# A recommender tower on one core: five middle tables picked in groups between the units of the second pass, three gathered by GpSimd

### What does this kernel compute?

```python
e = jnp.stack([tbl_0[ids[:, 0]], ..., tbl_31[ids[:, 31]]], axis=1)   # (2048, 32, 64)
s = jnp.sum(e, axis=-1)                                              # (2048, 32)
z = s[:, ROW] * s[:, COL]                                            # 496 pairs
h = jnp.concatenate([z, dense_ctx], axis=1)                          # 512
h = jnp.maximum(h @ W_top1 + b_top1, 0.0)                            # 512
h = jnp.maximum(h @ W_top2 + b_top2, 0.0)                            # 256
y = h @ W_top3                                                       # 1
# rows: small 1000 or 1250, middle 12500 (8 tables), large 125000 (3 tables)
```

### Which lines change?

- Five middle tables are still streamed and picked; three (their ids then stand with the large ones) are gathered by GpSimd: 96 indirect DMAs instead of 48. Rows of the four tables that only the second pass needs land in memory that is free by then.
- Two streamed tables still have their half rows added by the DMA; the other three come whole, as two halves of their rows, each summed by its own reduction.
- The mask of a middle table's low part is gone, with its TensorE products and ScalarE evictions: VectorE compares a row of 0 to 97 with the low part and multiplies, in place in PSUM, and the instruction's accumulator writes the sum.
- A middle pick is of one table and one group of 512 samples. Those of group 0 come before the second pass; those of groups 1 to 3 stand between the units of the second pass, as do ten of the twenty one-hots.
- All 16 small picks stand before the first pass. VectorE sums all middle tables before it takes the first middle pick.
- The first two bf16 parts of the row sums are read as the upper halves of float32 values, so that no cast is needed.
- GpSimd's gathers of the last four tables go by groups; group 1 waits for the third group of early inputs, groups 2 and 3 for the last row sum of a middle table.
- The transposes of the second pass use one bank, layer 2's second tile is split around the second of them, and layer 3 of all groups but two comes in the last group.

```diff
+NMID = 5
+NFIRST = 2
+HOT_RING = 10
+ADDED = (0, 1)
+NSLOT = 5
+SLOTS_OF = ((0,), (1,), (2, 3), (4, 0), (1, 2))
...
+GATHERED = LARGE + MIDDLE[NMID:]
+NSMALL, NBIG = len(SMALL), len(GATHERED)
 NSTREAM = NSMALL + NMID
-ORDER = SMALL + LARGE + MIDDLE
+ORDER = SMALL + GATHERED[:NFIRST] + MIDDLE[:NMID] + GATHERED[NFIRST:]
...
+def hots_beside(g, m):
+    n = HOT_RING
+    u = g * MT1 + m
+    return [j for j in range(n) if 1 + j * (MT1 * GROUPS - 4) // n == u]
+def late_hot(g, m):
+    j = HOT_RING + g * NMID + m
+    return [j] if g < GROUPS - 2 else []
+TAKES_BESIDE = ((0, 1), (2, 3), (4,), ())
...
+        q_sb = sb("q_sb", [P, 2 * NSTREAM + QM], F32)
+        lom = sb("lom", [P, TILES, NMID], F32)
+        iota = q_sb[:, 2 * NSTREAM:2 * NSTREAM + QM]
...
+        wide = sb("wide", [P, SCOLS_PAD], F32)
+        wrest = sb("wrest", [P, SCOLS_PAD], F32)
+        wlast = sb("wlast", [P, SCOLS_PAD], BF16)
+        msums = sb("msums", [P, NMID, QM], F32)
+        mrest = sb("mrest", [P, NMID, QM], F32)
+        mlast = sb("mlast", [P, NMID, QM], BF16)
+        def upper(x):
+            return x.bitcast(BF16).rearrange("p (c h) -> p c h", h=2)[:, :, 1]
+        parts = [upper(wide[:, :]), upper(wrest[:, :]), wlast[:, :]]
+        mparts = [[upper(msums[:, r, :]), upper(mrest[:, r, :]), mlast[:, r, :]] for r in range(NMID)]
...
+        rows = sb("rows", [P, NFIRST, TILES, D], F32)
+        hotm = sb("hotm", [P, HOT_RING, GB], BF16)
...
+        n_last = (NBIG - NFIRST) * GT * D
+        rows_a, rows_b = feat_rows[:, 0:n_last], prods[:, 0:n_last]
+        assert n_last <= min(BATCH // 2, GT * SCOLS)
+        n_h2 = GROUPS * MT2 * GB
+        rows_last = [x.rearrange("p (f t d) -> p f t d", f=NBIG - NFIRST, t=GT) for x in [rows_a, rows_b] + [
+            slots[:, :, :].rearrange("p s c -> p (s c)")[:, n_h2 + g * n_last:n_h2 + (g + 1) * n_last]
+            for g in range(GROUPS - 2)]]
...
+            for k in ADDED:
+                sp.dma_start(slots[:, SLOTS_OF[k][0], :], mids[k][:, 0, :]).then_inc(d_mid[k][0], 16)
+            sp.dma_start(dense_sb[:, :, :], dense).then_inc(d_dense, 16)
+            sp.dma_start(b1_sb[:, :], b1).then_inc(d_vec, 16)
+            sp.dma_start(b2_sb[:, :], b2).then_inc(d_vec, 16)
+            sp.dma_start(w3_sb[:, :], w3).then_inc(d_vec, 16)
+            sp.dma_start(w1_sb[:, :, :], w1).then_inc(d_w1, 16)
+            sp.dma_start(w2_sb[:, :, :], w2).then_inc(d_w2, 16)
+            def mid_half(k, i):
+                sp.dma_start(slots[:, SLOTS_OF[k][i], :], mids[k][:, i, :]).then_inc(d_mid[k][i], 16)
+            mid_half(2, 0)
+            mid_half(2, 1)
+            sp.wait_ge(featT_done, len(FEAT_BANKS))
+            mid_half(3, 0)
+            sp.wait_ge(mid_summed, pieces(0) + 1)
+            mid_half(3, 1)
+            sp.wait_ge(mid_summed, pieces(1) + 1)
+            mid_half(4, 0)
+            sp.wait_ge(mid_summed, pieces(2) + 1)
+            mid_half(4, 1)
...
             def add_half_rows(k):
-                i = k % NSLOT
-                pool.wait_ge(d_half[i], 16 * (k // NSLOT + 1))
-                pool.dma_start(slots[:, i, :], mids[k][:, 1, :], accum_op=ALU.add,
-                               max_dma_last_dim=2 * SLOT).then_inc(d_sum[i], 16)
-            for f in (0, 1):
-                for t in range(TILES // 2):
-                    gather(f, t)
-            for t in range(TILES // 2, TILES // 2 + GT):
-                gather(0, t)
-            add_half_rows(0)
-            add_half_rows(1)
+                pool.wait_ge(d_mid[k][0], 16)
+                pool.dma_start(slots[:, SLOTS_OF[k][0], :], mids[k][:, 1, :], accum_op=ALU.add,
+                               max_dma_last_dim=2 * SLOT).then_inc(d_added[k], 16)
+            def first_rows(g, t0, t1):
+                for t in range(g * GT + t0, g * GT + t1):
+                    for f in range(NFIRST):
+                        gather(f, t)
+            for g in range(GROUPS):
+                first_rows(g, 0, GT)
+                if g == 1:
+                    for k in ADDED:
+                        add_half_rows(k)
             pool.wait_ge(picked, SMALL_PICKS)
-            add_half_rows(2)
-            for t in range(TILES // 2 + GT, TILES):
-                gather(0, t)
-            for t in range(TILES // 2, TILES):
-                gather(1, t)
-            add_half_rows(3)
-            for t in range(TILES):
-                gather(2, t)
-                if t == 5:
-                    add_half_rows(4)
-                if t == 11:
-                    add_half_rows(5)
-            for k in range(6, NMID):
-                add_half_rows(k)
+            for g in range(GROUPS):
+                if g == 1:
+                    pool.wait_ge(zE_ready, 2)
+                if g == 2:
+                    pool.wait_ge(mid_summed, pieces(NMID))
+                for f in range(NFIRST, NBIG):
+                    for t in range(g * GT, (g + 1) * GT):
+                        gather(f, t)
...
-            def mid_hot(k, i):
-                if k >= 2 and i == 0:
-                    act.wait_ge(taken, mid_picks(k - 1))
-                if i < GROUPS:
-                    indicator(hotm[:, k % 2, i * GB:(i + 1) * GB], GB)
-                else:
-                    indicator(maskm[:, k % 2, (i - GROUPS) * GT:(i - GROUPS + 1) * GT, :], GT * QM, GT)
+            def mid_hot(j):
+                if j >= HOT_RING:
+                    act.wait_ge(picked, SMALL_PICKS + j - HOT_RING + 1)
+                indicator(hotm[:, j % HOT_RING, :], GB)
...
             act.wait_ge(d_vec, 48)
+            act.wait_ge(taken, SMALL_PICKS)
...
             def split_small():
...
+                for half in (0, 1):
+                    for ab in (0, 1):
+                        last = v.tensor_copy(halves(wide, half, 2)[ab], halves(sums, half, 1)[ab])
+                link(last)
+                link(v.tensor_tensor(wrest[:, :], wide[:, :], parts[0], ALU.subtract))
+                v.tensor_tensor(wlast[:, :], wrest[:, :], parts[1], ALU.subtract).then_inc(parts_ready, 1)
...
-            def mid_sums(k):
-                ms = msums[:, :]
-                dve.wait_ge(d_sum[k % NSLOT], 16 * (k // NSLOT + 1))
-                v.reduce_sum(ms, slots[:, k % NSLOT, :].rearrange("p (r d) -> p r d", d=DH),
-                             axis=AX.X).then_inc(mid_summed, 1)
-                dve.wait_ge(mid_summed, k + 1)
-                if k >= 2:
-                    dve.wait_ge(picked, mid_picks(k - 1))
-                mrest = rest[:, 0:QM]
-                link(v.tensor_copy(mparts[:, k % 2, 0, :], ms))
-                link(v.tensor_tensor(mrest, ms, mparts[:, k % 2, 0, :], ALU.subtract))
-                link(v.tensor_copy(mparts[:, k % 2, 1, :], mrest))
-                v.tensor_tensor(mparts[:, k % 2, 2, :], mrest, mparts[:, k % 2, 1, :],
-                                ALU.subtract).then_inc(mparts_ready, 1)
-            def mid_product(k, g):
-                n = mid_picks(k) + g
-                tt = slice(g * GT, (g + 1) * GT)
+            def mid_sum(k, i):
+                r = slots[:, SLOTS_OF[k][i], :]
+                if k in ADDED:
+                    dve.wait_ge(d_added[k], 16)
+                    v.reduce_sum(msums[:, k, :], r.rearrange("p (r d) -> p r d", d=DH), axis=AX.X).then_inc(mid_summed, 1)
+                else:
+                    dve.wait_ge(d_mid[k][i], 16)
+                    v.reduce_sum(msums[:, k, i * QM // 2:(i + 1) * QM // 2], r.rearrange("p (r d) -> p r d", d=D),
+                                 axis=AX.X).then_inc(mid_summed, 1)
+                if i + 1 < len(SLOTS_OF[k]):
+                    return
+                dve.wait_ge(mid_summed, pieces(k + 1))
+                link(v.tensor_tensor(mrest[:, k, :], msums[:, k, :], mparts[k][0], ALU.subtract))
+                v.tensor_tensor(mlast[:, k, :], mrest[:, k, :], mparts[k][1], ALU.subtract).then_inc(mparts_ready, 1)
+            def mid_take(j):
+                g, k = divmod(j, NMID)
+                n = SMALL_PICKS + j
                 dve.wait_ge(picked, n + 1)
-                v.tensor_tensor(prodm[:, tt, :], psL[:, n % 2, 0:GT * QM].rearrange("p (t q) -> p t q", t=GT),
-                                maskm[:, k % 2, tt, :], ALU.mult).then_inc(taken, 1)
-            def mid_take(k):
-                dve.wait_ge(hot_done, mid_hots(k + 1))
-                for g in range(GROUPS):
-                    mid_product(k, g)
-                dve.wait_ge(taken, mid_picks(k + 1))
-                link(v.reduce_sum(s[:, :, MID0 + k:MID0 + k + 1], prodm, axis=AX.X))
-            def last_take():
-                k = NMID - 1
-                dve.wait_ge(hot_done, mid_hots(k + 1))
-                for g in range(GROUPS):
-                    mid_product(k, g)
-                    dve.wait_ge(taken, mid_picks(k) + g + 1)
-                    tt = slice(g * GT, (g + 1) * GT)
-                    link(v.reduce_sum(s[:, tt, FIELDS - 1:FIELDS], prodm[:, tt, :], axis=AX.X))
```

(238 more changed lines are left out.)

127 lines of the change are left out of this document (41 added, 86 removed).

### What does the profiler show before the change?

The page is one execution under the profiler, slowest core; times in us unless marked ns, Lnnn a source line. Parts: engine busy times, 40 slices in busy tenths (PEclk is TensorE's granted clock), DMA queues, the critical chain, the costliest instruction groups (busy, mean ns, idle before and its releaser), DMA issues.

```text
span 234.0 us, 3631 instructions
## 1 busy us (share of the span) xinstructions
PE 187.0 (80%) x1484; PEld 110.6 (47%) x1484; DVE 135.0 (58%) x227; ACT 98.4 (42%) x188; POOL 59.1 (25%) x64
## 2 busy tenths in 40 slices
PE   0296989859999019999955486856999999999995
PEld 0142247634674015565535265556545645655543
DVE  1799955770489136949597997979462220341210
ACT  2299956664437104474631560611333224242221
POOL 1777762000047787774202000000000000000000
PEclk9999558985999956999995965557799999999998
DMA  6999999998029969999999950000000000000000
GB/s 170 415 400 404 373 404 334 316 242 178 4 24 211 353 161 215 345 231 344 231 341 215 217 120 0 1 0 3 0 0 1 0 0 3 0 0 0 0 3 1
DMA packets 6978, 36.63 MB, mean 157 GB/s; under 512 B 1905, under 2 KB 2033, under 8 KB 5297
## 3 DMA queue, kind: packets, MB, share of 16 engines
q0 software_dynamic: 3712, 14.42, 29.5%
q1 hardware_dynamic: 3024, 21.28, 23.2%
q10 hardware_dynamic: 224, 0.69, 1.0%
HBM read 36.38 MB, written 0.01 MB: 155 GB/s over the span
## 4 chain that ended last, share of the span: by engine, by line
PE 56%; DVE 30%; POOL 5%; issue 4%; DMA 3%; ACT 1%; SPq 0%; DVEq 0%; ACTq 0%
PE psH L800 23%; PE psH L809 12%; DVE msums L531 6%; DVE sums L649 6%; PE psL L759 5%; PE psL L745 5%; POOL rows L306 5%; DVE s L556 4%; DVE prods L548 4%; PE psL L820 3%; PE psZ L777 3%; DMA q_sb<-in_qconst 2%; PE psD L715 1%; PE psD L726 1%; DVE s L573 1%
## 5 line engine op out<-in xcount | busy, mean ns | idle before, releaser
L800 PE MATMUL psH<-zT,w_sb 128*128 128x512 f32 x128 | 64.0, 637 | 0.0
L306 POOL DMA_INDIRECT rows<-in_big,ids_sb x48 | 47.5, 990 | 18.7 <-issue 14.3
L759 PE MATMUL psL<-mparts,hotm 128*128 128x98 bf16 x384 | 25.5, 235 | 16.3 <-DVE prods L548 16.3
L800 PEld LDWEIGHTS psH<-zT,w_sb 128*128 128x128 f32 x128 | 25.0, 204 | 24.7 <-issue 22.4
L642 DVE TENSOR_TENSOR lot<-psH,lot 128x512 f32<-128x512 f32 x16 | 11.0, 690 | 37.8 <-PE psH L800 37.8
L759 PEld LDWEIGHTS psL<-mparts,hotm 128*128 128x128 bf16 x384 | 23.3, 114 | 19.1 <-DVE prods L548 17.9
L809 PE MATMUL psH<-lot,w_sb 128*128 128x512 f32 x64 | 28.6, 592 | 0.0
L531 DVE TENSOR_REDUCE msums<-slots 128x98 f32<-128x3136 f32 x8 | 27.3, 3416 | 0.2
L364 ACT ACTIVATE maskm<-psD 128x392 bf16<-128x392 f32 x32 | 13.7, 500 | 26.6 <-PE psD L731 26.6
L548 DVE TENSOR_TENSOR prods<-psL,maskm 128x392 f32<-128x392 f32 x32 | 17.3, 562 | 12.2 <-PE psL L759 12.2
L316 POOL DMA_DIRECT2D slots<-in_mid x8 | 10.5, 1307 | 47.4 <-PE psL L745 30.0
(11 more groups left out here) (61 smaller groups left out, 207.7 us busy)
## 6 DMA issues: line engine op xcount, KB each, us to landing
slots<-in_mid SPq DMA_DIRECT2D x8, 1568.0 KB, 18.0
slots<-in_mid POOLq DMA_DIRECT2D x8, 1568.0 KB, 18.8
lot<-in_small SPq DMA_DIRECT2D x4, 1568.0 KB, 14.8
w_sb<-in_w SPq DMA_DIRECT2D x1, 1024.0 KB, 24.7
rows<-in_big,ids_sb POOLq DMA_INDIRECT x48, 6.2
w_sb<-in_w SPq DMA_DIRECT2D x1, 512.0 KB, 9.1
hotc_sb<-in_hotc ACTq DMA_DIRECT2D x1, 456.0 KB, 5.5
ids_sb<-in_ids SPq DMA_DIRECT2D x1, 256.0 KB, 5.2
```

The source lines that it names most:

```text
L306: pool.indirect_dma_start(out=rows[:, f, t, :], out_offset=None, in_=big[f], in_offset=bass.IndirectOffsetOnAxis(ap=ids_sb[:, t, NSTREAM + ...
L759: last = t_.matmul(psL[:, n % 2, t * QM:(t + 1) * QM], hotm[:, k % 2, c:c + P], mparts[:, k % 2, i, :], start=(i == 0), stop=(i == 2))
L800: last = t_.matmul(psH[:, n % 2, :], w1_sb[:, k0 + c, m * P:(m + 1) * P], zT[:, u % 2, c, :], start=(c == 0), stop=(c == KE - 1))
```

### How fast was the old version?

| | before |
|---|---|
| time, median of 3 | 235.52 us |
| profiled execution's own time | 235.81 us |
| its span | 234.0 us |
| TensorE busy | 187.0 us (80%) |
| VectorE busy | 135.0 us (58%) |
| ScalarE busy | 98.4 us (42%) |
| GpSimd busy | 59.1 us (25%) |
| DMA | 36.63 MB, mean 157 GB/s |

### What did the forecast say?

The second pass was to start near 106 us, after VectorE's reductions and group 0's picks and late inputs; with 69 us as before, 11 us of picks and one-hots and 6 us of bubbles: 192 us span, 194 us time, range 187 to 206.

### What happened to the run time?

The kernel after takes 184.06 us (median of 10 runs, 181.72 to 184.77) against 235.59 us before (median of 10 runs, 231.95 to 236.41). The medians are 51.5 us apart.

A forecast was written before the change was run, and what follows sets the result against it.

The forecast's parts named there:

- the last term: Second pass: 6 us added for bubbles where VectorE finishes a group's late inputs and for a low clock at the start.
- The row sums stay eight reductions, 27.3 us, but can follow each other: VectorE before the second pass: eight reductions over streamed tables of 3.42 us, 27.3 us, without picks between them.
- The second pass starts near 106 us: Layer 1 of the second pass starts near 106 instead of 165 us, after group 0's picks and late inputs, 10 us.
- 59 (first pass starts), 95 (row sums done) and 106: First pass starts near 59 us, VectorE is done near 95, layer 1 of the second pass starts near 106.
- TensorE running well beside VectorE: Before the second pass: TensorE's first pass, some 36 us, fits beside VectorE's work, which is done near 95 us.
- Fifteen picks and ten one-hots, 10 to 11 us on TensorE: Second pass: fifteen picks of 0.55 us and ten one-hots of 0.22 us add 10 to 11 us on TensorE.
- 6 us for bubbles where VectorE finishes a group's late inputs and for a low clock at the start: Second pass: 6 us added to the span for these bubbles and the low clock.
- some 30 us more work in the second pass: VectorE in the second pass gets some 30 us more, beside 15 of 64, and should mostly keep up.
- With their waits the gathers end near 145 us, when only the last group needs them: GpSimd's 64 last gathers, 82 us from about 59, end near 145 us; the last group needs them near 165.
- The strongest way to the other side: Gathers slow to about 2.5 us each, last rows land near 217 us, total 238 us; slower by over 0.2%: 0.03.

### Why was the prediction too slow, though its direction and mechanism held?

The forecast was 194 us (187 to 206), faster with a chance of 0.96; the time was 184.06 us, 2.9 us below the range. The forecast span was 106 us to the second pass, 69 us as before, 11 us for picks and one-hots in it and 6 us for bubbles and a low clock, 192 us; measured were 103.4 + 68.9 + 10.2 + 0, 182.5 us. The step that failed is the last term.

**The main cause of the gain.** What stands between TensorE's first pass and its second shrank from 49.6 to 9.9 us, and the first pass itself from 65.1 to 37.4 us. Before, VectorE summed and picked the middle tables one after the other, for the whole batch, and the second pass waited for all of them. Layer 1 of the second pass started at 165.1 us of the span, and now starts at 103.4 us. That is 61.7 us earlier, and the second pass, longer by 10.2 us, gives those back: 51.5 us. VectorE's stretch from the first transposes to the second pass became 67.4 us shorter, by 36.5 us less work and 30.9 us less idle time, and starts 5.7 us later. The count of the work: takes of middle tables (VectorE's masking and summing of what TensorE picked) fell from 31.5 us to 5.1 us (15.2 us of this, fifteen takes of 1.01 us, moved into the second pass, and some 11 us were three tables' share), the splits of row sums into bf16 parts from 7.8 to 2.6 us, and 5.6 us of small takes now come before the first pass. That is 37.2 us; other small groups, such as the sums of the newly gathered rows, give 0.7 us back.

**What the parts are worth, each undone or tried alone.** Three more tables' picks in the kernel after cost 10.6 us. Takes between the row sums, as they were before, cost 5.6 us. All middle picks ahead of the second pass cost 3.5 us. Unsplit layer 2 at the group boundaries cost 3.2 us, and twenty mask products on TensorE 1.7 us. In the kernel before, freeing twelve gathers from their wait for the small picks gained 13.5 us by the medians and 11.4 us by the ratio of 0.951; moving the small picks ahead as well gained nothing more (222.0 against 221.8 us). These sum to 36 to 38 of 51.5 us. They were taken from two different kernels and need not add up. The splits, the takes over the whole batch and the smaller DMA traffic were not tried alone, and what carries the remaining 13 to 15 us stays open.

**The row sums stay eight reductions, 27.3 us, but can follow each other: right.** Eight of 3.41 us were measured, and VectorE was idle for only 2.9 of the 47.3 us between the first transposes and the second pass. Streaming three tables fewer did not save one reduction, since three of the five now take two each. The order alone was worth 5.6 us.

**The second pass starts near 106 us: 2.6 us too late.** It was put together from 59 (first pass starts), 95 (row sums done) and 106; the trace has 56.1, 93.0 and 103.4. What I took as TensorE running well beside VectorE was in fact a tie: the first pass ended at 93.48 us, and the twenty mask products, 3.5 us more on TensorE, moved the end of the first pass by 1.85 us, the rest being regained by a higher clock. So the kernel after has two limits there, 0.5 us apart; that shortening only one of them would give little follows from this, but was not tried.

**Fifteen picks and ten one-hots, 10 to 11 us on TensorE: right.** The picks take 8.3 us in the chain and the one-hots 2.2 us, and the second pass is 10.2 us longer.

**6 us for bubbles where VectorE finishes a group's late inputs and for a low clock at the start: this term failed.** It is two thirds of the 9.5 us by which the forecast span of 192 us missed, and without it the forecast would have been 188 us. TensorE has no idle time at the group boundaries: the second transposes follow half a tile of layer 2 directly, 121.57 us behind 119.85 + 1.72. With the two transposes together instead, three bubbles of 0.9 to 1.2 us appeared, and the kernel took 187.27 us, 3.2 us more; they were waits for ScalarE's copy of the transposed inputs and not for VectorE. The change had the split in it, and the forecast did not follow what it hides. It also gave VectorE some 30 us more work in the second pass, where the trace has 18.2 us more (34.8 against 16.6 us), so it saw less room than there was. With every masked product done twice, 5 us more a group, a group of the second pass grew by only 2.1 to 2.8 us. The low clock was largely counted twice. The first four matmuls of layer 1 did take 3.41 us in place of 1.72, but the 68.9 us of the kernel before contained such a start, 8.03 us for sixteen matmuls against 6.87: 1.7 us against 1.2.

**With their waits the gathers end near 145 us, when only the last group needs them: right in what matters.** GpSimd was done with the last gather at 137 us, and VectorE never waited for a gathered row between 50 us and the end. The strongest way to the other side, gathers slowed to 2.5 us, did not come: they took 0.94 to 1.0 us on average and 0.3 us of issue. (Its sum, the last rows near 217 us and 20 us behind them, gives 237 us of span, some 239 us of time, and not 238.) What the forecast lacked is how much the earlier hold had cost in the kernel before: 10.5 us of traced span, of which 8.5 us were the waits for those rows and 2.1 us waits for middle picks behind them.

### What carries over to other kernels?

Ask what stands between two dense passes of the engine that sets the end, and look at what that stretch waits for before moving work out of it. Here it went from 49.6 to 9.9 us; picking three tables fewer was worth 10.6 us, reductions that follow each other 5.6 us, gathers not held 11 to 13 us, and the exact place of the lookups only 3.5 of 51.5 us. When work is put among the units of a pass that keeps TensorE full, add its own TensorE time and nothing for bubbles, unless some engine's queue shows more work in a unit than the unit and the picks beside it last: four picks beside one unit did, at over 1 us of waiting a group, two did not. And don't add a start at low clock to a stretch that already began so.

### What did the runs show of the hardware?

- **The clock's moment moves.** The kernel after and the one with twenty mask products added have the same work up to 56 us. TensorE was busy there for 2.19 us between 53 and 56 us in the one and for 1.46 us between 54 and 56 us in the other, at a granted clock of 1.00. Then the clock was 0.50 from 56 to 62.3 us in the kernel after and stayed at 1.00 in the other: 1.2 against 2.4 GHz. The first four matmuls of layer 1 took 3.41 us in the one and 1.78 us in the other. So a difference of 1.6 us between two such kernels can be that alone. The Trainium skill, "TensorE: Matmul & The Clock Gate", section "What's actually happening", gives exactly two rates, with the half one as that of an idle array. The trace agrees with the two rates: four matmuls of one kind take 3.41 or 1.72 us. It had the half one also in a stretch without a gap, from 58.9 to 62.3 us.
- **A sum taken by the accumulator costs a second instruction, but little time.** The trace has 80 products of 320 ns and 80 reads of the accumulator of 140 ns, and they overlap: one product and read every 0.24 us, 1.01 us for a pick of four. A table's takes cost VectorE 4.05 us so, as much as the product and reduction before, 31.5 / 8 = 3.9 us: the takes moved, and three tables' were dropped, but none became cheaper. The Trainium skill, "VectorE: DVE Perf Modes", section "Two Vector instructions with no wait between them", says that an operation which writes out its accumulator is two instructions; the trace agrees.
- **Upper halves of float32 values as a bf16 operand were nearly free.** With every second 16-bit value read, the middle picks' matmuls of 98 columns take 209 ns on average, with packed ones 207 ns; for the small picks of 40 columns it is 183 to 190 against 182 to 187 ns.
